# Biases of the near keys in a context attention: five fp32 products with the identity per head, or three VectorE additions in PSUM

## The chip, the cores and the metric

One core of a Trainium2 chip runs the whole program. The metric is the device time of one execution in microseconds (us). A core has five engines with a queue of instructions each, in order: TensorE (PE, with its weight loads PEld), VectorE (DVE), ScalarE (ACT), GpSimd (POOL) and SyncE (SP, which issues DMAs). They meet through semaphores. Matrix products land in PSUM, eight banks of 512 fp32 columns on 128 partitions.

## What is computed

The program is a network of four layers. Each of the first three has an attention of 4 x 256 query tokens over 4 x 4096 context tokens, with 16 heads of width 16. The change is in that of layer 1, which has a bias for each head that depends on the distance of key and query:

```python
q = (hidden_states @ Wq).reshape(B, S, H, D).transpose(0, 2, 1, 3)
kv = (key_value_states @ Wkv).reshape(B, K, 2, H, D)
scores = jnp.einsum('bhsd,bhkd->bhsk', q, k)
rel = jnp.arange(K)[None, :] - jnp.arange(S)[:, None]
bias = rel_bias[_relative_position_bucket(rel)].transpose(2, 0, 1)[None]
attn = jax.nn.softmax(scores + bias, axis=-1)
out = jnp.einsum('bhsk,bhkd->bshd', attn, v).reshape(B, S, E)
return out @ Wo
```

The buckets end at a distance of 128. So all keys that lie further than that behind a query share one bias of their head, which the softmax takes no notice of, and only keys up to 128 ahead, and those behind, need a bias of their own. In tiles of 128 keys by 128 queries these are the five pairs (key tile, query tile) = (0,0), (0,1), (1,0), (1,1) and (2,1).

## The kernel before

`context_attention` (L2759) calls `attend_context` (L2240) once for each of the four batches of layers 0 and 1; layer 2 has a function of its own. `bias` is None in layer 0. In layer 1 it is a pair of tiles with the three 128x128 pieces of each head's bias (key tile minus query tile = -1, 0, 1): `bias[0]` with keys on the partitions, in fp32, and `bias[1]` with queries on the partitions, in bf16.

Every head goes through two stages, and PE works on two heads at once.

- Guards (L2303) of head h+1: 16 products of 128 queries by 512 keys (bf16), each into bank 4 or 5 in turn. DVE takes the maximum of each (`maxima`, L2431), and guard g waits until the maxima up to g-2 are there. The guards of keys 0 to 511 have the bias added by bf16 products with the identity (L2319). From the maxima comes a bound for each query, which is negated (L2438), turned by PE (`shift`, L2328) and placed as one more row of the queries (L2443).
- Units (eight a head, e = 0 to 7) of head h: `scores` (L2332) makes four products of 128 keys by 256 queries (L2343) into banks 0 and 1, or 2 and 3 in turn. ACT takes the exponential of the whole unit (L2519, 128x1024). `weigh` (L2351) multiplies it with the values (L2360, four products side by side in the array), summed into bank 6. ACT copies the sum of a head away (`take`, L2496) right after the exponential of the next head's first unit, and that head's first `weigh` waits for it. `output` (L2365) and `finish` (L2445) scale it.

In the first unit of each head in layer 1, five fp32 products of `core.ident` with `bias[0]` (L2346) follow the scores' products and add the biases to them in PSUM. A profile shows each as two records.

The order is written out by hand, from the table `GUARDS`: the guards in the units of batches 0 to 2 are 3, 3, 2, 2, 3, 3, 0, 0, and in batch 3 they are 2, 3, 2, 3, 2, 2, 2, 0. In unit e PE issues a guard, `scores`, a second guard, `weigh` of the unit before, and the guards that are left. Batches 0 to 2 also project keys and values of the following batch (`NextKeys`: L2114, L2137 on PE, L2168 and L2172 on ACT, L2194 on DVE, L2219 and L2221 on POOL); the halves of the product of keys (L2114) come at the ends of units 0 and 1. Batch 3 has none of that. The last head of a batch has no guards beside it.

DVE's queue in unit e is: the maxima of that unit's guards, then what is left of `NextKeys`, `negate`, `place_shift` and `finish`.

Of the kernel before, what the change touches and what calls it, by code (L numbers as in the profile page):

```python
# [11 lines left out]
ALU = mybir.AluOpType  # L12
# [3 lines left out]
P = 128  # L16
# [8 lines left out]
H, D = 16, 16  # L25
# [30 lines left out]
@contextmanager  # L56
def phase(core, *names):


    nc = core.nc  # L60
    core.count += 1
    sems = [nc.alloc_semaphore(f"p{core.count}_{n}") for n in names]
    with nc.Block() as block:
        yield (block, *sems)
    nc.clear_and_free_semaphores(sems)
    nc.all_engine_barrier()  # L66
# [2173 lines left out]
def attend_context(core, keys, v, qstack, kstack, slot, bias, att, coming=None, following=None):  # L2240
# [3 lines left out]
    nc, ps = core.nc, core.ps  # L2244
    QT = T // P
    NK = S // KC
    GU = QT * NK
    EU = KT // 4
# [10 lines left out]
    units_of = [range(sum(GUARDS[:e]), sum(GUARDS[:e + 1])) for e in range(EU)]  # L2259
    OUT, SPARE = 6, 7  # L2260
    with ExitStack() as c:
        sb = core.allocator(c)
        p = sb([P, 3, 4 * T])
        gm, neg = sb([P, 2, QT, NK]), sb([P, 2, QT])
        fold, osum, inv = core.fold, sb([P, 2, T]), sb([P, 2, QT])
        with phase(core, "k_a", "k_b", "k_c", "scored", "max_done", "neg_done", "neg_row", "shift_done", "qk",
                   "exp_done", "pv", "taken", "out_ready", "inv_done", "out_done", "cleared", "following_in",
                   *(NextKeys.NAMES if coming else ())) as (
                block, k_a, k_b, k_c, scored, max_done, neg_done, neg_row, shift_done, qk, exp_done, pv,
                taken, out_ready, inv_done, out_done, cleared, following_in, *next_sems):  # L2270
            k_in = (k_a, k_b, k_c)
            new = NextKeys(core, sb, next_sems, spare=SPARE, v_bank=SPARE, **coming) if coming else None

# [28 lines left out]
            def _(pe):  # L2302
# [29 lines left out]
                def scores(i):  # L2332

                    h, e = i // EU, i % EU
                    if e == 0:
                        pe.wait_ge(shift_done, h + 1)
                    if i >= 2:
                        pe.wait_ge(exp_done, i - 1)
                    for j in range(4):
                        kt = 4 * e + j  # L2340
                        out = ps[:, 2 * (i % 2) + j // 2, (j % 2) * T:(j % 2 + 1) * T]
                        near = [t for t in range(QT) if kt - t <= 1] if bias is not None else []
                        mm = nc.tensor.matmul(out, kstack[:, slot(h), kt * P:(kt + 1) * P], qstack[:, h, :],  # L2343
                                              start=True, stop=True, skip_group_check=bool(near))
                        for t in near:
                            mm = nc.tensor.matmul(out[:, t * P:(t + 1) * P], core.ident[:, :],  # L2346
                                                  bias[0][:, kt - t + 1, h, :], start=False, stop=True,
                                                  skip_group_check=True)
                    mm.then_inc(qk, 1)

                def weigh(i):  # L2351
# [39 lines left out]
                for i in range(H * EU):  # L2391
                    h, e = i // EU, i % EU
# [32 lines left out]
            @block.vector  # L2425
            def _(dve):
                nc.vector.memset(ps[:, OUT, 0:T], 0.0).then_inc(cleared, 1)

                def maxima(h, g):
                    dve.wait_ge(scored, GU * h + g + 1)  # L2430
                    nc.vector.tensor_reduce(gm[:, h % 2, g // NK, g % NK:g % NK + 1], ps[:, 4 + g % 2, :], AX.X,  # L2431
                                            ALU.max).then_inc(max_done, 1)

                def negate(h):
                    dve.wait_ge(max_done, GU * (h + 1))
                    if h >= 2:
                        dve.wait_ge(neg_row, h - 1)
                    nc.vector.tensor_reduce(neg[:, h % 2, :], gm[:, h % 2, :, :], AX.X, ALU.max,  # L2438
                                            negate=True).then_inc(neg_done, 1)

                def place_shift(h):
                    dve.wait_ge(neg_row, h + 1)
                    nc.vector.tensor_copy(qstack[SHIFT:ROWS, h, :], ps[SHIFT:ROWS, 4, 0:T]).then_inc(shift_done, 1)  # L2443

                def finish(h):  # L2445
                    dve.wait_ge(out_ready, h + 1)
                    o = ps[:, SPARE, 0:QT * VW].rearrange("p (t c) -> p t c", t=QT)
                    nc.vector.reciprocal(inv[:, h % 2, :], o[:, :, D]).then_inc(inv_done, 1)
                    dve.wait_ge(inv_done, h + 1)
                    for t in range(QT):  # L2450
                        last = nc.vector.tensor_scalar(att[:, t, h * D:(h + 1) * D], o[:, t, 0:D],
                                                       inv[:, h % 2, t:t + 1], None, ALU.mult)
                    last.then_inc(out_done, 1)

                for g in range(GU):
                    maxima(0, g)
                    if new and not rope and g == 9:
                        new.take_rest(dve, 0)
                    if new and rope and g == 11:
                        new.scale_sin(dve, 0)  # L2460
                negate(0)
                place_shift(0)
                if new and rope:
                    for quarter in range(3):
                        new.invert(dve, 0, quarter)
                for i in range(H * EU):
                    h, e = i // EU, i % EU
                    if h + 1 < H:
                        for g in units_of[e]:
                            maxima(h + 1, g)  # L2470
                    u = h + 1
                    if new and not rope and u < H and e == 2:
                        new.take_rest(dve, u)
                    if new and rope and e == 3:
                        new.take_rest(dve, u - 1)
                    if new and rope and u < H and e == 4:
                        new.scale_sin(dve, u)
                    if e == SHIFT_AT and h + 1 < H:
                        negate(h + 1)
                        place_shift(h + 1)  # L2480
                    if new and rope and u < H and e >= 5:
                        new.invert(dve, u, e - 5)
                    if new and rope and e == 0:
                        new.invert(dve, u - 1, 3)
                    if e == 7 and h >= 1:
                        finish(h - 1)
                finish(H - 1)

            @block.scalar
            def _(act):  # L2490
                def take(h):

                    act.wait_ge(pv, EU * (h + 1))
                    if h >= 2:
                        act.wait_ge(out_ready, h - 1)
                    nc.scalar.copy(osum[:, h % 2, :], ps[:, OUT, 0:T]).then_inc(taken, 1)  # L2496

                if new:
                    if rope:
                        new.copy_product(act, 0)  # L2500
                        new.take_root(act, 0)
                    else:
                        new.high(act, 0, nc.scalar.copy)
                    new.copy_values(act, 0, nc.scalar.copy)
                for i in range(H * EU):
                    h, e = i // EU, i % EU
                    u = h + 1
                    if new and not rope and u < H and e == 2:
                        new.high(act, u, nc.scalar.copy)
                    if new and not rope and u < H and e == 6:  # L2510
                        new.copy_values(act, u, nc.scalar.copy)
                    if new and rope and u < H and e == 2:
                        new.copy_product(act, u)
                    if new and rope and u < H and e == 3:
                        new.take_root(act, u)
                    act.wait_ge(qk, i + 1)
                    if i >= 3:
                        act.wait_ge(pv, i - 2)
                    nc.scalar.activation(p[:, i % 3, :].rearrange("p (b t) -> p b t", b=2),  # L2519
                                         ps[:, 2 * (i % 2):2 * (i % 2) + 2, :], ACT.Exp).then_inc(exp_done, 1)  # L2520
                    if e == 0 and h >= 1:
                        take(h - 1)
                    if new and rope and e == 2:
                        new.high(act, u - 1, nc.scalar.copy)
                    if new and rope and u < H and e == 6:
                        new.copy_values(act, u, nc.scalar.copy)
                take(H - 1)
# [510 lines left out]
```

## Time and profile before

| | us |
|---|---|
| median of 3 runs | 7321.39 (7313.24 to 7321.71) |
| the profiled execution, its own time | 7326.7 |
| its span in the profile | 7324.9 |
| PE busy over the span | 6076.4 (83%), 35500 products |
| DVE busy over the span | 4217.8 (58%) |
| ACT busy over the span | 3224.1 (44%) |
| products with the identity L2346 | 640 records, first at 2714.1, last at 3874.4 |

Shares over the span tell little here, since the span is a row of stages with limits of their own. Layer 1's context attention fills the time from 2711.5 to 3890. Within it the work of a head repeats itself to a few hundredths of a microsecond, so that one head can be followed instruction by instruction in the timeline. A record of a matmul is longer than the time that it keeps the engine to itself, because matmuls are pipelined; the distance between two starts is the cost.

### The profile page before, as it was taken

How to read it: one execution, taken by the hardware profiler on the slowest of the kernel's cores; microseconds unless marked ns; L12 is line 12 of the kernel's file. 1: busy time of each engine (PE TensorE's matmuls, PEld its weight loads, DVE VectorE, ACT ScalarE, POOL GpSimd, SP SyncE). 2: the span in 40 equal slices, each digit the busy share in tenths (PEclk: the TensorE clock that was granted, in tenths of full speed). 3: DMA queues.
4: the chain of work that ended last, by engine and by line, in shares of the span. 5: the costliest groups of instructions: out<-in, count | busy, mean ns of one | idle time of the engine just before them, and what ended most of it. 6: DMA issues, size and time to landing. Idle time of an engine off the chain costs nothing. (4 is left out here: it accounts for less than half of the span.)

```text
span 7324.9 us, 101148 instructions
## 1 busy us (share of the span) xinstructions
PE 6076.4 (83%) x35500; PEld 3373.9 (46%) x35500; DVE 4217.8 (58%) x8493; ACT 3224.1 (44%) x7821; POOL 1042.4 (14%) x1122
## 2 busy tenths in 40 slices
PE   6799999978288379999998897878877998987887
PEld 3344444423155245454445554333333565556754
DVE  8777787839311236666673332988987445535631
ACT  3566665510033125454453111988987223532211
POOL 4222221004423420000000002110100000001100
PEclk8899999979699689999998898999988678998998
DMA  3323231130288432222210113322321000022100
GB/s 114 92 74 96 78 91 61 51 107 0 99 259 258 134 115 85 75 79 79 64 53 28 36 35 106 97 85 83 97 62 61 1 1 7 1 84 67 49 19 24
DMA packets 281228, 550.02 MB, mean 75 GB/s; under 512 B 29726, under 2 KB 186789, under 8 KB 261909
## 3 DMA queue, kind: packets, MB, share of 16 engines
q1 hardware_dynamic: 262388, 493.46, 22.6%
q0 software_dynamic: 18336, 50.09, 1.9%
q8 instruction: 286, 4.69, 0.3%
q14 instruction: 218, 1.78, 0.1%
HBM read 414.73 MB, written 128.75 MB: 74 GB/s over the span
## 5 line engine op out<-in xcount | busy, mean ns | idle before, releaser
L2431 DVE TENSOR_REDUCE t<-banks 128x1 f32<-128x512 f32 x2048 | 1373.3, 690 | 369.7 <-PE banks L2314 302.8
L2519 ACT ACTIVATE t<-banks 128x1024 f32<-128x1024 f32 x1024 | 1044.2, 1025 | 768.1 <-PE banks L2343 763.3
L2747 ACT ACTIVATE t<-banks,t 128x256 f32<-128x256 f32 x2048 | 939.9, 529 | 77.7 <-DVE t L2684 55.0
L2314 PE MATMUL banks<-t 96*128 96x512 bf16 x2048 | 796.2, 394 | 109.9 <-PEq L66 59.4
L2684 DVE TENSOR_REDUCE t<-banks 128x4 f32<-128x1024 f32 x512 | 623.7, 1219 | 97.3 <-PE banks L2630 56.7
L2360 PE MATMUL banks<-t 128*17 128x256 f32 x8192 | 641.7, 385 | 20.8 <-ACT t L2519 17.5
L2343 PE MATMUL banks<-t 97*128 97x256 bf16 x4096 | 651.4, 273 | 0.0
L2747 ACT ACTIVATION_READ_ACCUMULATOR t<-banks,t 128x1 f32 x2048 | 512.5, 261 | 0.0
L2343 PEld LDWEIGHTS banks<-t 97*128 97x128 bf16 x4096 | 390.6, 98 | 256.7 <-issue 112.2
L2643 PE MATMUL banks<-t 128*17 128x256 f32 x4096 | 327.1, 405 | 160.8 <-DVE t L2695 109.2
L2314 PEld LDWEIGHTS banks<-t 96*128 96x128 bf16 x2048 | 198.7, 97 | 558.6 <-DVE t L2431 333.5
L2630 PE MATMUL banks<-t 96*128 96x256 bf16 x2048 | 328.1, 286 | 50.8 <-PEq L66 25.4
L2219 POOL CAST t<-t 128x512 bf16<-128x512 f32 x144 | 87.7, 609 | 1874.7 <-DVE t L2194 1874.7
L2114 PE MATMUL banks<-xn_feat,t 128*128 128x512 f32 x576 | 321.4, 642 | 13.7 <-issue 6.7
L2137 PE MATMUL banks<-t,xn_feat 128*128 128x256 f32 x1152 | 317.5, 398 | 1.1 <-DVE t L2182 1.1
L1556 ACT ACTIVATE t<-banks,t 128x256 f32<-128x256 f32 (+1 forms) x384 | 171.9, 453 | 331.6 <-DVE t L1522 331.5
L2630 PEld LDWEIGHTS banks<-t 96*128 96x128 bf16 x2048 | 185.1, 103 | 264.5 <-ACT t L2747 155.1
L1522 DVE TENSOR_REDUCE t<-banks 128x1 f32<-128x256 f32 (+1 forms) x384 | 136.6, 398 | 280.8 <-PE banks L1658 158.1
L1198 DVE TENSOR_TENSOR t<-banks,t 128x192 f32<-128x192 f32 x127 | 45.5, 358 | 435.8 <-ACT t L1179 435.8
L2360 PEld LDWEIGHTS banks<-t 128*17 128x17 f32 x8192 | 136.1, 95 | 314.1 <-issue 254.6
L575 PE MATMUL banks<-t 128*128 128x256 f32 x1024 | 239.5, 391 | 32.1 <-DMA t<-in_ctxT 32.1
L2137 PEld LDWEIGHTS banks<-t,xn_feat 128*128 128x128 f32 x1152 | 205.4, 191 | 102.2 <-issue 58.9
(418 smaller groups left out, 10058.8 us busy)
## 6 DMA issues: line engine op xcount, KB each, us to landing
t<-in_L_ffn_w SPq DMA_DIRECT2D x127, 640.0 KB, 5.3
scratch_k<-t SPq DMA_DIRECT2D x192, 384.0 KB, 15.0
t<-scratch_k SPq DMA_DIRECT2D x192, 384.0 KB
t<-scratch_k SPq DMA_DIRECT2D x192, 256.0 KB
xn_feat<-in_ctxT SPq DMA_DIRECT2D x72, 512.0 KB, 15.7
t<-in_ctxT SPq DMA_DIRECT2D x56, 512.0 KB
t<-scratch_k SPq DMA_DIRECT2D x192, 128.0 KB
t<-in_L_ffn_w SPq DMA_DIRECT2D x18, 1024.0 KB
```

Source lines behind the costliest of these rows:

```text
L575: mm = nc.tensor.matmul(out, ctx[:, ch % 2, k, (2 * i + t) * P:(2 * i + t + 1) * P], wkv[:, k, kind * C:(kind + 1) * C], start=k == 0, sto ...
L2114: mm = self.core.nc.tensor.matmul(self.out, self.w[:, k, f * P:(f + 1) * P], self.ctx[:, c % 2, k, :], start=k == 0, stop=k == CT - 1)
L2137: mm = nc.tensor.matmul(self.v_out[:, t * C:(t + 1) * C], self.ctx[:, c % 2, k, (2 * f + t) * P:(2 * f + t + 1) * P], self.w_v[:, k, :], s ...
L2314: mm = nc.tensor.matmul(ps[:, 4 + g % 2, :], qstack[0:SHIFT, h, t * P:(t + 1) * P], kstack[0:SHIFT, slot(h), kc * KC:(kc + 1) * KC], start ...
L2343: mm = nc.tensor.matmul(out, kstack[:, slot(h), kt * P:(kt + 1) * P], qstack[:, h, :], start=True, stop=True, skip_group_check=bool(near))
L2360: mm = nc.tensor.matmul(ps[PART * j:PART * j + VW, OUT, 0:T], v[:, 4 * e + j, h, :], p[:, i % 3, j * T:(j + 1) * T], start=e == 0, stop=e ...
L2431: nc.vector.tensor_reduce(gm[:, h % 2, g // NK, g % NK:g % NK + 1], ps[:, 4 + g % 2, :], AX.X, ALU.max).then_inc(max_done, 1)
L2519: nc.scalar.activation(p[:, i % 3, :].rearrange("p (b t) -> p b t", b=2), ps[:, 2 * (i % 2):2 * (i % 2) + 2, :], ACT.Exp).then_inc(exp_don ...
L2630: mm = nc.tensor.matmul(ps[:, 2 * (i % 3) + j // 2, (j % 2) * T:(j % 2 + 1) * T], kstack[0:SHIFT, slot(h), kt * P:(kt + 1) * P], qstack[0: ...
L2643: mm = nc.tensor.matmul(ps[PART * j:PART * j + VW, OUT, 0:T], scaled[:, i % SL, j, :], p[:, i % SL, j * T:(j + 1) * T], start=e == 0, stop ...
L2684: nc.vector.tensor_reduce(nm[:, i % 4, :], ps[:, 2 * (i % 3):2 * (i % 3) + 2, :].rearrange("p b (j t) -> p (b j) t", j=2), AX.X, ALU.max, ...
L2747: nc.scalar.activation(p[:, i % SL, j * T:(j + 1) * T], ps[:, 2 * (i % 3) + j // 2, (j % 2) * T:(j % 2 + 1) * T], ACT.Exp, bias=nm[:, i % ...
```

## The change

In `scores` the five products with the identity go. A new step `add_near(h)` in DVE's queue adds the biases to the scores in PSUM, in place, by three `tensor_tensor` additions: 128x256 (tile 1, the pairs (0,0) and (1,1)), 128x128 (tile 0, the pair (0,1)) and 128x256 (tile 2, the pairs (1,0) and (2,1)). It stands in unit 0, between the maximum of that unit's first guard and those of its others, waits for the unit's scores, and the third addition signals `biased`. ACT's exponential of unit 0 waits for `biased` as well. The phase has one semaphore more, in layer 0 too.

```diff
@@ scores @@
-                        near = [t for t in range(QT) if kt - t <= 1] if bias is not None else []
                         mm = nc.tensor.matmul(out, kstack[:, slot(h), kt * P:(kt + 1) * P], qstack[:, h, :],
-                                              start=True, stop=True, skip_group_check=bool(near))
-                        for t in near:
-                            mm = nc.tensor.matmul(out[:, t * P:(t + 1) * P], core.ident[:, :],
-                                                  bias[0][:, kt - t + 1, h, :], start=False, stop=True,
-                                                  skip_group_check=True)
+                                              start=True, stop=True)
@@ DVE @@
+                def add_near(h):
+
+                    dve.wait_ge(qk, EU * h + 1)
+                    first = 2 * (EU * h % 2)
+                    unit = ps[:, first:first + 2, :].rearrange("p b (j t) -> p (b j) t", t=P)
+                    for tile, pieces in ((1, (0, 3)), (0, (1,)), (2, (2, 5))):
+                        near = unit[:, pieces[0]:pieces[-1] + 1:3, :]
+                        last = nc.vector.tensor_tensor(
+                            near, bias[0][:, tile:tile + 1, h, :].to_broadcast([P, len(pieces), P]), near, ALU.add)
+                    last.then_inc(biased, 1)
@@ DVE, the loop over units @@
                     if h + 1 < H:
-                        for g in units_of[e]:
+                        for g in units_of[e][0:1]:
+                            maxima(h + 1, g)
+                    if bias is not None and e == 0:
+                        add_near(h)
+                    if h + 1 < H:
+                        for g in units_of[e][1:]:
                             maxima(h + 1, g)
@@ ACT @@
                     act.wait_ge(qk, i + 1)
+                    if bias is not None and e == 0:
+                        act.wait_ge(biased, h + 1)
                     if i >= 3:
                         act.wait_ge(pv, i - 2)
```

## Rows read from the trace of the kernel before

**Rows 1.** Stretches: busy PE, PEld, DVE, ACT, POOL; granted clock, DMA, GB/s.

```profile
3000.00:3290.00 290.00, 284.44 (x2210) 149.70 (x2210) 198.26 (x345) 142.25 (x165) 28.22 (x32) 0.98 0.30 83
...
3621.00:3890.00 269.00, 255.11 (x2171) 123.05 (x2171) 188.13 (x339) 135.90 (x145) 0.00 (x0) 0.96 0.15 45
...
3640.00:3645.00 5.00, 4.67 (x20) 3.54 (x21) 1.08 (x2) 0.82 (x1) 0.00 (x0) 0.50 0.13 56
```

**Rows 2.** Timeline of PE, a head of batch 1: start, us, what.

```profile
3094.62 0.27 PE L2343 MATMUL banks<-t 97*128 97x256 bf16 x1
3094.73 0.61 PE L2346 MATMUL banks<-t,ident 128*128 128x128 f32 x4
...
3096.07 0.27 PE L2343 MATMUL banks<-t 97*128 97x256 bf16 x1
3096.18 0.38 PE L2314 MATMUL banks<-t 96*128 96x512 bf16 x1
3096.49 0.63 PE L2360 MATMUL banks<-t 128*17 128x256 f32 x8
3097.05 0.39 PE L2314 MATMUL banks<-t 96*128 96x512 bf16 x1
3097.28 1.02 PE L2114 MATMUL banks<-xn_feat,t 128*128 128x512 f32 x2
3098.14 0.38 PE L2314 MATMUL banks<-t 96*128 96x512 bf16 x1
```

**Rows 3.** Timeline of DVE and ACT, the same head, idle time in brackets.

```profile
3094.82 0.69 DVE L2431 TENSOR_REDUCE t<-banks 128x1 f32<-128x512 f32 x1 [0.85 <-PE banks L2319]
3096.38 1.02 ACT L2519 ACTIVATE t<-banks 128x1024 f32<-128x1024 f32 x1 [1.53 <-PE banks L2343]
3096.60 0.69 DVE L2431 TENSOR_REDUCE t<-banks 128x1 f32<-128x512 f32 x1 [1.09 <-PE banks L2314]
3097.30 0.37 ACT L2496 COPY t<-banks 128x256 f32<-128x256 f32 x1
```

**Rows 4.** Groups of DVE instructions by line and shape over the whole span.

```profile
L1642 DVE TENSOR_TENSOR t<-banks,t 128x256 f32<-128x256 f32 x64 | 27.2, 424 | 7.6 <-PE banks L1616 3.5
L1241 DVE TENSOR_TENSOR t<-banks,t 128x128 f32<-128x128 f32 x8 | 2.3, 292 | 7.2 <-PE banks L209 7.2
L2427 DVE MEMSET banks<- 128x256 f32 x8 | 2.2, 272 | 46.3 <-PEq L66 45.5 <-ACTq L66 0.8
L238 DVE MEMSET zeros<- 128x256 f32 x1 | 0.3, 272 | 0.0
L2015 DVE TENSOR_TENSOR t<-t 128x512 f32<-128x512 f32 x20 | 28.0, 1401 | 0.7
L2011 DVE TENSOR_TENSOR t<-banks,t 128x512 f32<-128x512 f32 x20 | 13.6, 681 | 7.4 <-PE banks L1934 7.4
```

**Rows 5.** Timeline: two DVE additions in a row, and POOL in a head.

```profile
5680.06 0.43 DVE L1646 TENSOR_TENSOR t<-t 128x256 f32<-128x256 f32 x1
5680.40 0.42 DVE L1640 TENSOR_TENSOR t<-t 128x256 f32<-128x256 f32 x1
...
3103.18 0.61 POOL L2219 CAST t<-t 128x512 bf16<-128x512 f32 x1 [16.18 <-DVE t L2194]
```

**Rows 6.** Timeline of a head of batch 3: PE, PEld and DVE.

```profile
3704.13 0.27 PE L2343 MATMUL banks<-t 97*128 97x256 bf16 x1
...
3707.54 0.63 PE L2360 MATMUL banks<-t 128*17 128x256 f32 x8
...
3708.39 0.10 PEld L2314 LDWEIGHTS banks<-t 96*128 96x128 bf16 x1 [0.20 <-DVE t L2431]
...
3708.52 1.89 DVE L2431 TENSOR_REDUCE t<-banks 128x1 f32<-128x512 f32 x3 [0.19 <-PE banks L2314]
...
3709.27 0.39 PE L2314 MATMUL banks<-t 96*128 96x512 bf16 x1
```

More of the change, by code:

```diff
@@ L2266, in attend_context @@
         with phase(core, "k_a", "k_b", "k_c", "scored", "max_done", "neg_done", "neg_row", "shift_done", "qk",
-                   "exp_done", "pv", "taken", "out_ready", "inv_done", "out_done", "cleared", "following_in",
+                   "exp_done", "pv", "taken", "out_ready", "inv_done", "out_done", "cleared", "biased", "following_in",
                    *(NextKeys.NAMES if coming else ())) as (
                 block, k_a, k_b, k_c, scored, max_done, neg_done, neg_row, shift_done, qk, exp_done, pv,
-                taken, out_ready, inv_done, out_done, cleared, following_in, *next_sems):
+                taken, out_ready, inv_done, out_done, cleared, biased, following_in, *next_sems):
             k_in = (k_a, k_b, k_c)
```

## The prediction

> **What bounds the kernel now.** I read the stretches first, then who waited for whom within layer 1's context attention, then one head instruction by instruction. In batch 1 PE is busy 284.44 of 290 us, DVE 198.26, ACT 142.25 [rows 1], and the timeline of a head says it more sharply: from one PE group to the next there is only the time that its columns need (0.11 us for 256 columns of bf16, 0.22 to 0.23 for a guard, 0.86 for a half of the key product), plus about 0.1 at each change between `weigh` and the others [rows 2]. So the end of a head is set by PE's own order. DVE has holes: it idled 1.09 us before the second maximum, because PE was busy with the first unit and its five products, and ACT idled 1.53 before the exponential of that unit [rows 3]. Batch 3 has less work for PE, and there DVE begins to hold PE back: guard 5 waits for a maximum (0.20 in the weight load's bracket), and guard 6 does too [rows 6].
>
> **What is removed.** The first product of the unit starts at 3094.62 and the last at 3096.07, 1.45 later; three steps of 0.11 would have taken 0.33 to 0.34 [rows 2]. So the five products cost PE 1.11 us per head, or 10 records at 0.11. There are 64 heads: 71 us, if PE could use it all.
>
> **The price of the additions.** No row shows an addition with its output in PSUM. Nearest are: 128x256 out of PSUM into SBUF 0.424, the same within SBUF 0.42 to 0.43, 128x128 0.292; and a memset of 128x256 takes 272 ns into PSUM and 272 into SBUF [rows 4, 5]. So neither side of PSUM adds anything that is seen, and I take 0.42, 0.29 and 0.42. The record is not the distance: an addition of 0.43 is followed after 0.34 by the next [rows 5], and three maxima of 0.69 end 1.89 after the first start, so they start 0.60 apart [rows 6]. Each instruction that need not wait starts some 0.08 before the end of the one ahead. So the three end 0.34 + 0.21 + 0.42 = 0.97 after the first starts, and take 0.34 + 0.21 + 0.34 = 0.89 of DVE's queue. Above that, the far bound is twice: additions in layer 0's projection take 1401 ns where one of the same shape takes 681 [rows 4], which makes the three 0.97 + 1.13 = 2.1. Below, I see nothing that could make them shorter than their columns, so 0.1 less at most.
>
> **A head of batches 0 to 2**, with 0 at the unit's first product (3094.62). PE without the five products: guard 1 at 0.45, `weigh` 0.76, guard 2 1.32, key product 1.55, guard 3 at 3.52 - 1.11 = 2.41 [rows 2]. DVE: the first maximum starts at 0.20 as now; the scores are visible 0.31 after their last product starts (3096.07 to 3096.38) [rows 2, 3], at 0.64; the additions start behind the maximum, at 0.20 + 0.61 = 0.81, and end at 1.78. Queued behind them is the second maximum: 1.70 to 2.39. Guard 3 waits for that one. A maximum's end releases PE after 0.06: one that starts at 3708.52 and takes 0.69 ends at 3709.21, and guard 6, which waits for it, starts at 3709.27 [rows 6], so guard 3 starts at 2.45 instead of 2.41: 0.04 is lost. The exponential waits for `biased` and starts at 1.83, against 1.76 now [rows 2, 3]. Behind it on ACT is `take`, for which the next `weigh` waits: that ends at 1.83 + 0.92 + 0.37 = 3.12, and `weigh` is due at 2.45 + 0.22 (guard 3) + 0.44 (four scores) + 0.31 (guard 4) = 3.42. It is covered by 0.3, less the 0.1 or so from `take` to PE. The third maximum (2.31 to 3.00) is in time for guard 4 (3.10). From then on all is as before, only sooner. Gain 1.11 - 0.04 = 1.07 per head. What is late next is PE's own order again.
>
> **A head of batch 3.** Unit 0 has only guards 0 and 1 here, no key product; scores 1 follows guard 2, and guard 3 is due already at 1.98. It waits until 2.45. Then `weigh` waits for `take`: 3.12 plus 0.14 for its release (an estimate: 0.04 to 0.06 as above, and a weight load of 0.1 that can't run ahead of the wait) is 3.26, against 3.41 now [rows 6]. Guard 4 comes at 3.82, its maximum starts 0.42 later and ends at 4.93, and guard 6, which waits for it, starts at 5.00 instead of 5.14 (3709.27) [rows 6]. So only 0.14 of the 1.11 stays: two waits take the place of the products.
>
> **The other heads.** The first head of a batch has no `weigh` and no `take` in unit 0. PE gets to guard 2 at 0.67 and waits for the first maximum until 0.95, and gets to guard 3 at 2.04 and waits until 2.45: 1.11 - 0.28 - 0.41 = 0.42. Batch 3 starts at the lower clock, 1.2 GHz (granted 0.50) [rows 1], where the products cost twice as much, and I count batch 0 the same: 1 us for both. The last head of a batch has no guards and is bound by ACT, with nothing queued ahead of the additions: the exponential starts at 0.64 + 0.97 + 0.06 = 1.67 instead of 1.76, about 0.08 each.
>
> **The sum.** 42 x 1.07 = 44.9; first heads 3 x 0.42 + 1 = 2.3; batch 3 14 x 0.14 = 2.0; last heads 4 x 0.08 = 0.3: 49.5 us. The additional semaphore and the longer wait list of ACT I put at nothing: they lie under the 0.2 of cover above; if that were gone they would cost 0.05 x 64 = 3. Against the execution's own 7326.7 that is 7277.2. The runs' median lies 5.3 below it, so the median after is forecast at 7272.
>
> **A rule of the skill against this.** Additions in a row start 0.34 apart at a record of 0.43 [rows 5]. The Trainium skill, "VectorE: DVE Perf Modes", section "The DRAIN you can't avoid", says that the next instruction does not start until the pipeline has emptied, and adds that one that isn't held starts earlier. Here the rows side with the second half; the first would be rival 1. The same page, section "The TRN2 errata", gives VectorE 120 cycles of fixed time with PSUM as source and 58 from SBUF; the rows show 424 and 425 ns, no difference. By that table's 65 ns on each addition the sum would be 38 instead of 49.5.
>
> **Rivals.**
> 1. *No overlap in place.* Writing where it reads, an addition might start only after the end of the one ahead, and the next maximum too. Against it: no row of two successive instructions with work ready shows such a gap; for it: none of them writes PSUM. Four boundaries of 0.08 are 0.33 on DVE ahead of guard 3, and 0.25 ahead of the exponential. Heads of batches 0 to 2 then gain 0.74, first heads 0.1, batch 3 loses 0.15 to 0.19, last heads lose 0.17: 31.1 + 1.3 - 2.5 - 0.7 = 29, so 7292.
> 2. *DVE becomes the bound, slower than before.* All that the additions cost beyond 0.97 goes one to one into guard 3, and in batch 3 into the exponential and `take`: some 60 heads pay it. The gain is gone when they cost 0.83 more, 0.28 each. At twice the price (1.13 more) 42 heads lose 0.06, three first heads 0.7, the 15 of batch 3 and the last heads about 1: -2.5 - 2.1 + 1 - 18 = -22, so 7343. For it: the 1401 ns rows. Against it: in batches 0 to 2 POOL works at 3103.18, 8.6 us behind the additions [rows 5], and in batch 3 not at all [rows 1], so whatever slowed those rows by another engine's work isn't there.
> 3. *The clock takes it back.* PE has waits where it had none; granted clock is 0.96 in batch 3, where it waits most, and 0.98 in batch 1 [rows 1]. If batches 0 to 2 fell to 0.96 too, 2% of 870 us is 17 of the 49.5: 7289.
> 4. *It doesn't do what it says.* If the release by way of DVE cost so much that ACT fell behind throughout, PE would lose at `weigh` what it won at `scores`: gain near 0, 7321. ACT's 142 of 290 us speak against it [rows 1].
>
> **How the numbers follow.** Forecast as summed 0.62; rival 1 0.14; rival 2 0.07; rival 3 0.07; rival 4 0.05; the rest, 0.05, between. The forecast's own range is 7264 to 7279: the median of three runs varies by some 4, and the additions by 0.1. To hold 8 in 10 the range has to take in rivals 1 and 3, so 7262 to 7296. A measurement of this kernel can tell 0.2% (15 us) from no change. Faster by more than that: the forecast and rivals 1 and 3, and part of the rest, 0.84; within it: rival 4 and part of rival 2 and the rest, 0.09; slower: 0.07.
>
> **What would show it.** In the profile after: the next guard 0.45 behind the unit's first product; three additions of 0.42, 0.29, 0.42 starting 0.34 and 0.21 apart, 0.81 behind that product; guard 3 at 2.45 with a short wait for a maximum; exponential at 1.83; head period in batches 0 to 2 shorter by 1.07, in batch 3 by 0.14, PE waiting for ACT at the first `weigh` there. Wrong would be: additions above 0.5, a gap between them, a period of batch 3 above the present one, or a lower granted clock.

## The result, and the profile after

The changed kernel takes 7276.57 us (median of 4 runs, 7269.98 to 7280.08) against 7321.35 before: a ratio of 0.994, 95% interval 0.9923 to 0.9958, or 45 us less. Run again beside other kernels it gave 7274.44 against 7316.27, a ratio of 0.9942 (0.9925 to 0.9958). The profiled execution took 7273.7 us with a span of 7271.7, which is 53 less than that of before; two executions of the same kernel differ by several microseconds in stages that nothing has touched, so the lengths of heads in the trace say more here than the totals. The medians moved by 45 us, the profiled executions by 53.

The three additions, by line:

```profile
L2443 DVE TENSOR_TENSOR banks<-t,banks x192: 287/419/430, 2715.6 to 3827.5; 128x256 f32<-128x256 f32 x128, 128x128 f32<-128x128 f32 x64
```

The products with the identity are gone, and 192 additions (3 x 64) of 0.287 to 0.430 us are there. A head of batch 1, the timelines of PE, DVE and ACT one after another (start, us, what):

```profile
3110.67 0.60 PE L2342 MATMUL banks<-t 97*128 97x256 bf16 x4
3111.11 0.38 PE L2314 MATMUL banks<-t 96*128 96x512 bf16 x1
3111.42 0.63 PE L2355 MATMUL banks<-t 128*17 128x256 f32 x8
3111.98 0.39 PE L2314 MATMUL banks<-t 96*128 96x512 bf16 x1
3112.20 1.02 PE L2114 MATMUL banks<-xn_feat,t 128*128 128x512 f32 x2
3113.08 0.39 PE L2314 MATMUL banks<-t 96*128 96x512 bf16 x1
...
3110.87 0.69 DVE L2426 TENSOR_REDUCE t<-banks 128x1 f32<-128x512 f32 x1 [0.86 <-PE banks L2319]
3111.48 0.95 DVE L2443 TENSOR_TENSOR banks<-t,banks 128x256 f32<-128x256 f32 x3
3112.33 2.52 DVE L2426 TENSOR_REDUCE t<-banks 128x1 f32<-128x512 f32 x4
...
3112.51 1.02 ACT L2532 ACTIVATE t<-banks 128x1024 f32<-128x1024 f32 x1 [1.61 <-DVE banks L2443]
3113.43 0.37 ACT L2507 COPY t<-banks 128x256 f32<-128x256 f32 x1
```

This is the place of [rows 2, 3]. The next guard now comes 0.44 behind the unit's first product (3110.67 to 3111.11), not 1.56. The additions start 0.81 behind it, right after the first maximum, and the hole of 1.09 us in VectorE's queue is gone. Guard 3 starts at 3113.08, 2.41 behind, which is all but when PE gets to it anyway: the starts in front of it lie 0.44, 0.31, 0.56, 0.22 and 0.88 apart, and only the last of these, 0.86 before, is 0.02 longer. The exponential waits for the additions and starts 1.84 behind, against 1.76 before.

The same part of a head of batch 3, which answers to [rows 6]:

```profile
3674.18 0.60 PE L2342 MATMUL banks<-t 97*128 97x256 bf16 x4
...
3676.58 0.39 PE L2314 MATMUL banks<-t 96*128 96x512 bf16 x1 [0.27 <-DVE t L2426]
3677.45 0.63 PE L2355 MATMUL banks<-t 128*17 128x256 f32 x8 [0.48 <-ACT t L2507]
3678.01 0.61 PE L2314 MATMUL banks<-t 96*128 96x512 bf16 x2
...
3679.18 0.39 PE L2314 MATMUL banks<-t 96*128 96x512 bf16 x1
...
3676.94 0.37 ACT L2507 COPY t<-banks 128x256 f32<-128x256 f32 x1
```

Here PE waits twice where it waited for nothing before: for VectorE's second maximum, ahead of guard 3, and for ACT's copy, ahead of the first `weigh` (3.27 behind the first product). Guard 6 is at 5.00, against 5.14 before.

Head lengths, from the start of a head's first exponential to that of the next one's, in us. The first head of a batch is head 0, the last is head 15. "Whole batches" is from the first exponential to the end of the last. The last row begins at the batch's first product of `scores` instead, which is where the prediction puts its 0.

| | before | after |
|---|---|---|
| batches 0 to 2, heads 1 to 13 | 18.01 to 18.03 | 16.92, one or two a batch 17.2 to 17.6 |
| batches 0 to 2, first head | 17.03, 16.91, 16.91 | 16.01, 16.46, 16.45 |
| batch 3, heads 1 to 13 | 15.39 to 15.40 | 15.25 to 15.27 |
| batch 3, first head | 15.53 | 17.28 |
| whole batches 0 to 3 | 278.8, 278.7, 278.7, 240.0 | 262.9, 263.2, 263.2, 239.7 |
| the same from the first product | 282.1, 280.5, 281.7, 243.2 | 266.3, 265.0, 265.0, 241.8 |

Between exponentials batches 0 to 2 gave 47.0 us and batch 3, which has a quarter of the heads, 0.3. From the first product on they gave 47.9 and 1.4, so 49.2 in all, because the first unit of a batch, where five products stood, is counted too. The stretches between the batches took 1.9 longer, batch 0 began 0.5 later, and behind batch 3 the changed kernel was 6.4 shorter. None of these three was edited.

Batch 0 has a wait more that no forecast names. In the layer's first exponential ScalarE loads a table first (`ACT_TABLE_LOAD`, 1.28 us). Before, that load was over before the unit's first product. Now it waits for the additions as well:

```profile
2711.05 1.28 ACT L2519 ACT_TABLE_LOAD   x1
2713.93 0.42 PE L2343 MATMUL banks<-t 97*128 97x256 bf16 x1
2717.16 1.02 ACT L2519 ACTIVATE t<-banks 128x1024 f32<-128x1024 f32 x1 [4.83 <-PE banks L2343]
```

```profile
2714.48 1.06 PE L2342 MATMUL banks<-t 97*128 97x256 bf16 x4
2716.62 1.28 ACT L2532 ACT_TABLE_LOAD   x1 [5.60 <-DVE banks L2443]
2717.91 1.94 ACT L2532 ACTIVATE t<-banks 128x1024 f32<-128x1024 f32 x2
2718.99 0.63 PE L2355 MATMUL banks<-t 128*17 128x256 f32 x8 [0.43 <-ACT t L2532]
```

The first group is before, the second after. After the change the first exponential starts 3.43 behind the first product, and PE waits 0.43 for that exponential's end. In e1_none below, which has no wait for additions, the load is back at 2707.34, ahead of the first product at 2709.13. What the late load costs in all no run separates.

### The profile page after: what moved, and what is told of

Read it like the earlier page. It is cut to its first block and busy times, and to the rows that moved or that the text cites. A ratio compares the mean times of both kernels' runs of the same rounds, so it can differ in the third digit from the quotient of the medians.

```text
span 7271.7 us, 100064 instructions
## 1 busy us (share of the span) xinstructions
PE 6008.0 (83%) x34860; PEld 3298.0 (45%) x34860; DVE 4255.8 (59%) x8685; ACT 3222.3 (44%) x7821; POOL 1042.6 (14%) x1122
## 5 line engine op out<-in xcount | busy, mean ns | idle before, releaser
L2342 PE MATMUL banks<-t 97*128 97x256 bf16 x4096 | 621.1, 273 | 0.0
L575 PE MATMUL banks<-t 128*128 128x256 f32 x1024 | 238.7, 390 | 31.5 <-DMA t<-in_ctxT 31.5
```

The lines of the kernel that those rows point to most:

```text
L575: mm = nc.tensor.matmul(out, ctx[:, ch % 2, k, (2 * i + t) * P:(2 * i + t + 1) * P], wkv[:, k, kind * C:(kind + 1) * C], start=k == 0, sto ...
```

## The experiments

All start from the changed kernel, e9 from e3. Each ratio is to the kernel before, measured alongside. For e1, e2 and e3 "the run beside them" is the changed kernel measured alongside too, which is e4. The other experiments had only the kernel before beside them, so their medians compare with the changed kernel only by the ratios.

**e4_after.** The changed kernel itself.

> The changed kernel again, beside the others: periods 16.92 and 15.26, 7270 to 7280 us. Whether batch 3's first head takes 17.3 us again (its clock came late) or 15.4 says whether that was chance.

Measured: 7274.44 us, 16.92 and 15.26 again, 239.9 for batch 3. Its first head took 17.48, so the long one was not in one execution alone (but see e7).

**e1_none.** No additions: this kernel leaves the biases of the near keys out.

```diff
-                    if bias is not None and e == 0:
-                        add_near(h)
@@ ACT @@
-                    if bias is not None and e == 0:
-                        act.wait_ge(biased, h + 1)
```

> Left out: the biases of the near keys altogether (neither products nor additions), so that only the additions' price differs from the changed kernel. Theory (PE's order is the bound in batches 0 to 2 and the additions lie in a hole of VectorE; in batch 3 they hold PE back through guard 3 and through the first exponential and its copy): head period in batches 0 to 2 stays at 16.91 to 16.92, in batch 3 it falls from 15.26 to about 14.28, first and last heads gain 0.3 to 0.9; about 17 us less than the changed kernel in all, some 7258. Rival (VectorE's 0.9 us is paid in every head): the period of batches 0 to 2 falls by 0.5 to 0.9 as well, 40 us or more less in all.

Measured: 7253.38 us, ratio 0.9914 (0.9898 to 0.9931), 21 less than the run beside it. Batches 0 to 2: 16.89 to 16.91 a head, but for one of 17.2 to 17.5 in each. Batch 3: 14.27 to 14.81, 226.9 for the batch instead of 239.9. The theory holds and the rival falls: where PE's order is the bound, three additions per head cost 0.02 us. In batch 3 they cost 13 us of 240. There, without additions, the heads no longer had one length, because of waits that the changed kernel doesn't have (the waits of batch 3, all heads but the first and last):

```profile
PEld banks L2314 <- DMA t<-scratch_k: 4.2, 9, 0.7
PE banks L2314 <- DMA t<-scratch_k: 3.3, 8, 0.6
```

At 14.3 us a head, the loads of the keys are late.

**e2_twice.** Each addition done a second time, behind the first three, so that the biases count twice.

```diff
+                    last.then_inc(added, 1)
+                    dve.wait_ge(added, h + 1)
+                    for tile, pieces in ((1, (0, 3)), (0, (1,)), (2, (2, 5))):
+                        ...
                     last.then_inc(biased, 1)
```

> The biases are added a second time (wrong values, the time is what counts): 1.01 us more on VectorE in unit 0, with the wait for the first three. Theory (the hole is used up to 0.01 us, so all that the additions cost beyond the present goes one to one into every head): period 16.92 to 17.93 in batches 0 to 2, 15.26 to 16.27 in batch 3, 64 us more than the changed kernel in all, so some 20 us slower than the kernel before. Rival (the hole has room, or VectorE catches up within the head): under 0.3 us per head, 20 us in all.

Measured: 7359.55 us, ratio 1.0065 (1.0048 to 1.0082): 85 more than the run beside it, and slower than before. DVE and PE of a head of batch 1:

```profile
3136.80 0.60 PE L2342 MATMUL banks<-t 97*128 97x256 bf16 x4
...
3137.61 0.95 DVE L2443 TENSOR_TENSOR banks<-t,banks 128x256 f32<-128x256 f32 x3
3138.59 0.96 DVE L2449 TENSOR_TENSOR banks<-t,banks 128x256 f32<-128x256 f32 x3
3139.46 1.88 DVE L2426 TENSOR_REDUCE t<-banks 128x1 f32<-128x512 f32 x3
...
3140.20 0.39 PE L2314 MATMUL banks<-t 96*128 96x512 bf16 x1 [0.84 <-DVE t L2426]
```

The second maximum starts 2.66 behind the unit's first product instead of 1.66, and guard 3 at 3.40 instead of 2.41. Heads of batches 0 to 2 take 17.91 to 17.93 (one 18.19), so the additional time goes one to one into the head, and batch 3 has heads of 16.25, as expected. But it also has heads of 17.5, 18.9 and 19.0. Batch 3 took 273.1 us, 33 more, where 16 heads of 1.01 make 16. The granted clock shows where the rest is (stretches of batch 3: busy PE, PEld, DVE, ACT, POOL; granted clock, DMA share, GB/s):

```profile
3703.00:3709.00 6.00, 6.00 (x31) 2.17 (x31) 2.85 (x5) 2.09 (x3) 0.00 (x0) 0.50 0.17 57
3655.00:3923.00 268.00, 238.31 (x1931) 101.46 (x1930) 196.19 (x396) 130.45 (x141) 0.00 (x0) 0.90 0.13 39
```

In the middle of the batch PE fell to the lower level, 1.2 GHz, again and again. In the changed kernel it stays at 1.00 through all of batch 3 but its start. In e2 the last heads of batches 0 and 1 met a granted 0.50 as well (2993 to 2996, for example) and took 11.2 instead of 9.8. No run fills these waits, so for e2 the cause is read from the clock beside the long heads and from e9 below.

**e3_late.** The additions behind the second maximum.

```diff
-                        for g in units_of[e][0:1]:
+                        for g in units_of[e][0:2]:
                             maxima(h + 1, g)
                     if bias is not None and e == 0:
                         add_near(h)
                     if h + 1 < H:
-                        for g in units_of[e][1:]:
+                        for g in units_of[e][2:]:
```

> The additions stand behind the second maximum instead of the first. Theory: guard 3 no longer waits, but the exponential starts 0.65 later, its copy ends at 3.77, and the first weigh starts at 3.92 behind the unit's first product instead of 3.38 (3.27 in batch 3): period 16.92 to 17.46 in batches 0 to 2, 15.26 to 15.9 in batch 3, some 34 us more in all. Rival (the wait of guard 3 is what costs in batch 3): period of batch 3 falls to about 14.9, and batches 0 to 2 stay within 0.05.

Measured: 7316.22 us, ratio 0.9999 (0.9989 to 1.0008): the same as before the change, 42 more than the run beside it. Batches 0 to 2: 17.46 to 17.47 a head. Batch 3, heads 1 to 13: 15.91 to 15.92 in six, but 17.14 to 17.19 in six and 18.70 in one. Head 14 took 16.24, against 14.69 in e9 below, so it is an eighth long one. The batch took 260.4. So the first `weigh` is the tighter of the two waits, as the theory has it, and the rival falls. Again the clock comes on top of it:

```profile
3711.00:3715.00 4.00, 4.00 (x22) 1.77 (x21) 2.26 (x4) 1.02 (x1) 0.00 (x0) 0.50 0.12 45
3626.00:3881.00 255.00, 228.23 (x1930) 99.88 (x1932) 181.58 (x350) 130.52 (x140) 0.00 (x0) 0.94 0.14 41
```

**e9_late_fill.** The kernel of e3 with idle products (their results are not used) in the wait for that first `weigh`, in batch 3 alone.

```diff
+                    if bias is not None and coming is None and e == 1 and guards:
+                        if h >= 2:
+                            pe.wait_ge(out_done, h - 1)
+                        for _ in range(4):
+                            nc.tensor.matmul(ps[:, SPARE, :], qstack[0:SHIFT, h, 0:P],
+                                             kstack[0:SHIFT, slot(h), 0:KC], start=True, stop=True)
                     if i >= 1:
                         weigh(i - 1)
```

> The kernel of e3 (additions behind the second maximum) with four idle products of 512 columns a head in batch 3, into a bank that is free then, where PE waits some 1.7 us for the first weigh. Their results are not used. Theory (the heads of 17.2 and 18.7 us in e3's batch 3 are the granted clock, which fell to 0.50 because PE waited in every head): with the wait filled the clock stays at 1.00 and all heads of batch 3 take 15.92, so batch 3 is some 12 to 15 us shorter, by doing more. Rival (the long heads come from the order of the queues or from DMAs): they stay.

Measured: 7306.49 us, ratio 0.9982 (0.9973 to 0.9992). All heads 1 to 13 of batch 3 take 15.91 to 15.93, and the batch 247.4 instead of 260.4, with 60 more products in it:

```profile
3697.17 1.02 PE L2398 MATMUL banks<-t 96*128 96x512 bf16 x4
3698.90 0.63 PE L2355 MATMUL banks<-t 128*17 128x256 f32 x8 [0.71 <-ACT t L2513]
...
3620.00:3865.00 245.00, 229.39 (x2001) 102.74 (x2003) 182.74 (x354) 131.45 (x141) 0.00 (x0) 1.00 0.14 43
```

The first two rows are the timeline, the last is the stretch of the batch with the clock at 1.00. PE still waits 0.71 for that `weigh`, where in an undisturbed head of e3 it waited 1.57. So the long heads of e3 were PE's clock, and it fell because PE waited. The first head is part of the 13 us: 16.42 against 17.61, with the full clock 2.3 us after the first exponential instead of 6.2.

**e5_take.** ACT's copy ahead of the exponential.

```diff
+                    if bias is not None and e == 0 and h >= 1:
+                        take(h - 1)
                     act.wait_ge(qk, i + 1)
@@ behind the exponential @@
-                    if e == 0 and h >= 1:
+                    if bias is None and e == 0 and h >= 1:
                         take(h - 1)
```

> The changed kernel with the copy of the last head's sum (take) ahead of the first unit's exponential on ScalarE instead of behind it, in layer 1. Theory (in batch 3 the first weigh waits for additions, then exponential, then copy, 3.27 behind the unit's first product; in batches 0 to 2 it is covered): weigh starts at 3.0, guard 6 at 4.73 instead of 5.00, period of batch 3 15.26 to 15.0; batches 0 to 2 stay at 16.92; 4 to 5 us less in all. Rival (guard 3's wait for the maximum alone sets batch 3's period): 15.26 as before.

Measured: 7266.1 us, ratio 0.9927 (0.9912 to 0.9942). Heads of batch 3: mostly 14.90, the batch 233.5; batches 0 to 2 16.92. In a head of batch 3:

```profile
3670.25 0.60 PE L2342 MATMUL banks<-t 97*128 97x256 bf16 x4
...
3673.16 0.63 PE L2355 MATMUL banks<-t 128*17 128x256 f32 x8
...
3671.69 0.37 ACT L2507 COPY t<-banks 128x256 f32<-128x256 f32 x1 [2.37 <-PE banks L2355]
3672.08 1.94 ACT L2534 ACTIVATE t<-banks 128x1024 f32<-128x1024 f32 x2
```

`weigh` starts 2.91 behind the first product, against 3.27, and the head is shorter by just that 0.36, not by 0.26: it is released 0.05 after the exponential's end, while behind the copy it took 0.14.

**e6_guards.** One guard moved to a later unit in batch 3. The table serves layer 0's last batch too, so that changes with it.

```diff
-        GUARDS, SHIFT_AT = (2, 3, 2, 3, 2, 2, 2, 0), 7
+        GUARDS, SHIFT_AT = (2, 2, 3, 3, 2, 2, 2, 0), 7
```

> The changed kernel with batch 3's guards given out as 2, 2, 3, 3, 2, 2, 2, 0 (one guard moved from unit 1 to unit 2). Theory (guards 4 to 6 wait because DVE starts the second maximum only behind the additions): guard 7 at 5.66 instead of 5.88 behind the unit's first product, period 15.26 to 15.04, 3 us less in all. Rival (another order only moves the wait to the guards of unit 2 or 3): 15.26 or more.

Measured: heads of batch 3 15.25 to 15.27, as without it. The theory falls: the wait only moves on. The median, 7264.81 us (0.9932, 0.9917 to 0.9947), is lower than that of the changed kernel all the same, with heads of the same length in all four batches; in its profile layer 1's first exponential comes 7 us sooner. Some 5 of these were won before layer 0's last batch began, so ahead of anything that the edit touches. That is how far a median may be trusted.

**e7_queries.** The load of the next batch's queries behind the store of new keys.

```diff
-                    if following and h == 2:
-                        sp.dma_start(following[2][0:SHIFT], following[0]).then_inc(following_in, 16)
@@
                         new.store(sp, h)
+                    if following and h == 2:
+                        sp.dma_start(following[2][0:SHIFT], following[0]).then_inc(following_in, 16)
```

> The changed kernel with the load of the next batch's queries (768 KB, issued in head 2 right behind that head's key loads) issued behind that head's store of new keys. Theory (one head after it is 0.3 to 0.65 us longer in each of batches 0 to 2, since keys of head 4 or 5 share the queues with the queries and heads have become shorter than these loads): all heads after the first at 16.92; 2 us less in all. Rival (the heads' lengthening comes from something else, or the load disturbs another head instead): a head of 17.2 or more stays.

Measured, in a single run: 7284.7 us. Beyond 16.92, heads 2 to 4 took 0.23, 0.18 and 0.00 us more in the three batches (sums), against 0.65, 0.50 and 0.52 in the changed kernel and 0.63, 0.18 and 0.26 in its second profile. Smaller, but not gone, and by this profile alone well inside what one differs from the next; e8 says more. The total says nothing on it. Batch 3, where nothing was changed, had a first head of 16.37 here and took 238.7.

**e8_all.** e5, e6 and e7 together.

> The edits of e5, e6 and e7 together. Theory: weigh at 3.0, guard 7 at 5.39 instead of 5.88, period of batch 3 14.77 unless the key loads are late (without additions the heads of batch 3 varied from 14.27 to 14.8 by waits for keys); batches 0 to 2 16.92; some 10 us less than the changed kernel, about 7264. Rival (keys' loads bound batch 3 at about 15): no more than 5 us less.

Measured: 7264.42 us (5 runs), ratio 0.9924 (0.9911 to 0.9938). Heads of batch 3 14.90 again, not 14.77, and few waits for keys, so neither the theory's last step nor the rival's bound of 15 is right: in batch 3 it is e5 alone that counts. It is the lowest ratio among the kernels that compute everything, with an interval that overlaps those of e5 and of the changed kernel. Only the batch's length (234.1, and 233.5 in e5, against 238.7 to 239.9 in the four profiles of the copy behind) says clearly that the copy ahead is worth 5 to 6 us.

e8 also speaks for the theory of e7. Heads 2 to 4 took 16.91 to 16.93 in all three batches. In every profile of a kernel with 16.92 a head and the load at its old place (the changed kernel twice, e5, e6, e10) each of the three batches has one of 17.09 or more there. In batches 0 to 2 e5 and e8 differ by e7's edit alone, and PE's weight loads waited for keys (the first row is e5, the second e8):

```profile
PEld banks L2314 <- DMA t<-scratch_k: 4.4, 5, 1.0
PEld banks L2314 <- DMA t<-scratch_k: 1.3, 2, 0.9
```

What it saves is 1 to 2 us in all, and a head of 17.21 in batch 1 stays, in e5 as in e8; the next one, of 16.62, makes up for it.

**e10_first_fill.** Ten idle fp32 products in the first two units of batch 3's first head.

```diff
+                    if bias is not None and coming is None and i < 2:
+                        for _ in range(5):
+                            nc.tensor.matmul(ps[:, SPARE, 0:P], core.ident[:, :], bias[0][:, 0, h, :],
+                                             start=True, stop=True)
```

> The changed kernel with ten fp32 products with the identity in the first two units of batch 3's first head alone, results not used (before, five of them stood there for the biases). Theory (that head takes 17.3 to 17.5 us instead of 15.5 because PE, with the products gone, does less and waits more while its clock is at 0.50, and is granted the full clock later): full clock returns within 2 to 4 us of the first exponential, first head 15.5 to 16.3, all others 15.26. Rival (chance of phase, or the products' own 4 us at half clock eat it up): 17.3 or more.

Measured, in a single run: 7272.0 us; the full clock was back 3.1 us after the first exponential, which is what was expected, but the head took 18.07, more than in any profile of the same batch 3 without them (17.28, 17.48, 16.37). So these ten products cost more than the earlier clock gave back, and the theory falls for this filling. It doesn't fall for every one: e9 puts four bf16 products into that head's second unit, and its first head was 1.2 shorter than that of e3. These are single profiles.

## Why the prediction was right, step by step

- *PE's order bounds batches 0 to 2.* Shown by e1: without the additions a head is 0.02 shorter.
- *The products cost 1.11 per head, and 1.07 stay.* The head went from 18.02 to 16.92, 1.10. The 0.04 at guard 3 were 0.01 to 0.02: the second maximum started at 1.66 behind the first product, not 1.70.
- *Price of the additions in PSUM.* 0.42, 0.29 and 0.42, spaced 0.33 and 0.20, as the rows of additions out of PSUM had it. The bound of twice, and rival 1 with no overlap, fall. The three together take 0.95, and the next maximum starts before they have ended.
- *One to one beyond the hole.* Shown by e2: the second maximum starts 1.00 later and heads are 1.00 longer. Rival 2's mechanism is thus real, with its place (guard 3), and its price was too low, since it left out the clock: its case of 1.13 more was put at 22 us slower than before, and e2, with 1.00, is 43 slower. Rival 4 falls with the 1.10 per head.
- *Batch 3 keeps 0.14.* 15.39 to 15.26, with guard 3 at 2.40, `weigh` at 3.27 and guard 6 at 5.00, each within 0.05 of the forecast. That the copy is the tighter wait is shown by e5 and e3.
- *Last heads 0.08 each.* From its first product to its end the last head went from 11.55 to 11.47, in batch 3 from 11.10 to 11.02.
- *First heads.* From first product to first product they gave 0.44 in batch 1, with 0.42 forecast, 0.91 in batch 0 and 1.65 in batch 2. Before, both of these started at a granted 0.50, which the forecast says of batch 0 alone; after, batch 2 started at 1.00. **In batch 3 this step failed**: 0.60 lost, and 0.79 in e4, where some 1 was to be won. It is the term "+ 1 us for both". The sum doesn't follow that text either, since it counts three heads at 0.42 and 1 us for the fourth. The four together gave 2.4, with 2.3 forecast, and that is luck: batch 2's clock made up for batch 3's.
- *Why batch 3's first head lost.* By exponentials it is 1.75 longer, of which 1.07 is only that the first exponential starts 2.16 behind the first product instead of 3.23. In both profiles of the changed kernel the clock was still at 0.50 some 7 us after the first exponential, while before it had risen 1.5 us after it. With no additions at all the first head took 15.30, and with the copy ahead 16.18. That the waits delay the clock is likely by these and by e9, but e10 didn't show it, and e7, where nothing in batch 3 was changed, had 16.37. It stays open how much of the loss is the phase at which the batch starts.
- *A wait put at nothing.* The longer wait list of ACT moved the table load of batch 0 behind the additions. It is one place in the layer and not the 64 that the sum weighs, and what it costs there no run separates.
- *Not foreseen: late keys.* Shorter heads leave less time for the DMAs of the next keys. PE's weight loads waited 4.5 us for them from batch 0 to batch 2, in 6 places, 5 of them within heads:

```profile
PEld banks L2314 <- DMA t<-scratch_k: 4.5, 6, 1.1
PEld banks L2314 <- DMA t<-scratch_k: 3.6, 2, 2.8
```

The first row is after, the second before, where only the starts of batches waited. It lengthened four heads by 1.7 us in all. e7 and e8 put most of it on the load of the next batch's queries, which shares that time.
- *The clock as rival 3.* Its numbers were misread: the 0.98 and 0.96 are the starts of the batches, and from the second head on the kernel before had 1.00 in all four, so no wait had cost any clock yet. After, it took nothing back in batches 0 to 2 (granted 1.00 from the second head on). In batch 3, where PE's busy time fell from 228.7 to 216.1 of 232 us, it held too. But e3 shows how near that was: 0.65 us more of waiting per head, and clock and waits together ate the whole gain.
- *The sum.* 7277.2 for the execution's own time, 7273.7 measured; 7272 for the median, 7276.6 and 7274.4. From first products 49.5 was forecast and 49.2 measured: 44.6 of 44.9 in the heads of batches 0 to 2 (1.3 more by the larger gain, 1.7 less by keys), 1.9 of 2.0 in those of batch 3, 2.4 of 2.3 in first heads, 0.3 of 0.3 in last heads. The rest of the 53, 6.4 behind the batches less 2.4 ahead of and between them, is no work of the change, and that the total still came near is in part luck.

## What to carry to other kernels

Follow one period of the pipeline instruction by instruction, and put the moved work where the receiving engine idles just then: place mattered as much as price, since the same three additions one maximum later cost all that they had won, some 13 of these 42 us by the clock that the longer wait brought down. Work that goes from a full engine to one with spare time is worth its whole length only until the next engine's queue is the later one; in a stage where the full engine isn't full, count the waits that take its place. When PE begins to wait in a regular way, look at the granted clock in that stage before believing any sum.

## What the runs showed of the hardware

- VectorE adds in place in PSUM at the price of the additions into SBUF: 0.42 us for 128x256 in fp32, 0.29 for 128x128. Each starts 0.09 before the one ahead ends, though it writes the same banks.
- A kernel became 13 us faster in a stage (260.4 to 247.4) by 60 products of no use: with a wait of some 1.6 us a head at the first `weigh` PE lost the full clock in eight of heads 1 to 14, and with half of that wait filled in none. One profile of each.
- ACT's end released the waiting `weigh` after 0.05 us where it was the exponential's (e5) and after 0.14 where it was the copy's (the changed kernel), in all heads of batch 3 with such a wait. Why they differ stays open.
- With the wait for the additions ahead of the exponential, ScalarE's table load of 1.28 us came behind the additions too, once in the layer. Before, and in e1, it was over when the unit's first product began.
